# A two-layer graph block: o of the last eight batches in SBUF, work of the last six moved between engines, and both ends in new orders

## The diff under test

The loop in the middle keeps its steps. Outside it:

- `add_bias` of the last eight batches writes o to a new SBUF tile `o_sb`; statistics, scaling and the addition of x read it there, and the projection after it waits for `o_made` in place of `t_made`.
- The factor 1 + gamma * rstd of the last six batches is computed by GpSimd, in place of ScalarE.
- The last six batches' u is squared and summed over 257 columns by ScalarE, in place of VectorE's statistics; the 257th column holds sqrt(D * EPS), for the epsilon.
- `xb` has 6 buffers in place of 8, and `x1_bias` 4 in place of 8.
- The written-out orders ahead of the loop and behind it are new on all four engines.

```diff
-    XR, PR, VR, BR, SR, OR = 4, 4, 8, 8, 8, 4
+    KEPT_O = B - 8
+    XR, PR, VR, BR, SR, OR = 4, 4, 8, 6, 8, 4
-        u_sb = sb("u_sb", [128, SR, D])
+        u_sb, u_squared = sb("u_sb", [128, SR, D + 1]), sb("u_squared", [128, 2, D + 1])
 # GpSimd
             def u_power(b):
-                pool.wait_ge(u_moments, b + 1)
+                pool.wait_ge(squares_made, b - ALONE + 1)
+            def o_factor(b):
+                pool.wait_ge(o_rstd_made, b + 1)
+                nc.gpsimd.tensor_scalar(o_mult[:, b % PR], gamma_b[:], o_rstd[:, b % SR], 1.0,
+                                        ALU.mult, ALU.add).then_inc(last_mult_made, 1)
 # ScalarE
+            def u_squares(b):
+                if b == ALONE:
+                    act.wait_ge(last_set, 1)
+                if b >= ALONE + 2:
+                    act.wait_ge(squares_made, b - ALONE - 1)
+                act.wait_ge(u_made, b + 1)
+                nc.scalar.activation(u_squared[:, b % 2], u_sb[:, b % SR], ACT.Square, scale=float(D) ** -0.5,
+                                     accum_out=tu_mv[:, (b + LATE) % 8, 1, 1:2]).then_inc(squares_made, 1)
 # VectorE
+            def o_of(b):
+                return o_sb[:, b % PR] if b >= KEPT_O else w_bank[:, 0:D]
             def add_bias(b):
-                nc.vector.tensor_tensor(w_bank[:, 0:D], w_bank[:, 0:D], b_proj_c[:], ALU.add).then_inc(o_made, 1)
+                nc.vector.tensor_tensor(o_of(b), w_bank[:, 0:D], b_proj_c[:], ALU.add).then_inc(o_made, 1)
             def scale_o(b):
-                dve.wait_ge(o_mult_made, b + 1)
-                nc.vector.tensor_tensor(w_bank[:, 0:D], w_bank[:, 0:D], o_mult[:, b % PR], ALU.mult).then_inc(o_scaled, 1)
+                if b < ALONE:
+                    dve.wait_ge(o_mult_made, b + 1)
+                else:
+                    dve.wait_ge(last_mult_made, b - ALONE + 1)
+                nc.vector.tensor_tensor(o_of(b), o_of(b), o_mult[:, b % PR], ALU.mult).then_inc(o_scaled, 1)
 # TensorE, start
+            scores_of(0, 2)
             values_of(0)
-            scores_of(0, 2)
...
 # TensorE, end
-            pe.wait_ge(t_made, 61)
-            project_whole(61)
...
+            pe.wait_ge(o_made, 61)
+            project_whole(61)
 # VectorE, the last steps
             add_x1(61)
-            u_statistics(60)
             normalise_t(63)
-            u_statistics(61)
-            u_aggregate(60)
-            u_aggregate(61)
             add_x1(62)
-            u_statistics(62)
-            u_aggregate(62)
             add_x1(63)
-            u_statistics(63)
-            u_aggregate(63)
```

More of the change, by code:

```diff
@@ L251, in _ @@
             normalise_probs(0, 0)
-            add_beta(1)
+            add_beta(0)
+            x_t_low(3)
             normalise_probs(1, 0)
             x_t_high(4)
-            x_t_low(3)
+            add_beta(1)
+            add_beta(2)
             normalise_probs(0, 1)
             normalise_probs(1, 1)
-            add_beta(2)
-            o_power(0)
+            x_t_high(5)
             normalise_probs(0, 2)
[L261 to L269, removed]
             add_beta(3)
             add_beta(4)
+            o_power(0)
+            normalise_probs(1, 2)
+            x_t_low(4)
+            normalise_probs(1, 3)
+            normalise_probs(0, 3)
+            tu_power(0)
+            o_power(1)
+            bias_x1(0)
             normalise_probs(0, 4)
+            normalise_probs(1, 4)
             tu_power(1)
@@ L291, in _ @@
                 normalise_probs(0, t - 1)
+            x_t_high(31)
+            add_beta(55)
+            bias_x1(51)
+            tu_power(52)
+            o_power(53)
             normalise_probs(1, 55)
[L293 to L296, removed]
             normalise_probs(0, 56)
             x_t_low(31)
+            o_power(54)
+            tu_power(53)
             normalise_probs(1, 56)
-            tu_power(53)
-            o_power(54)
+            add_beta(56)
@@ L302, in _ @@
+            add_beta(57)
+            normalise_probs(0, 57)
+            normalise_probs(1, 57)
             bias_x1(52)
-            normalise_probs(0, 57)
-            add_beta(55)
-            normalise_probs(1, 57)
+            normalise_probs(0, 58)
             bias_x1(53)
-            add_beta(56)
+            add_beta(58)
+            o_power(55)
             tu_power(54)
-            o_power(55)
             normalise_probs(1, 58)
-            add_beta(57)
-            add_beta(58)
-            normalise_probs(0, 58)
+            add_beta(59)
@@ L314, in _ @@
+            normalise_probs(1, 59)
             bias_x1(54)
+            add_beta(60)
+            tu_power(55)
             o_power(56)
-            tu_power(55)
-            add_beta(59)
-            add_beta(60)
+            normalise_probs(0, 59)
             bias_x1(55)
             o_power(57)
-            normalise_probs(0, 59)
-            normalise_probs(1, 59)
             tu_power(56)
+            normalise_probs(1, 60)
+            add_beta(61)
             normalise_probs(0, 60)
+            bias_x1(56)
@@ L325, in _ @@
             o_power(58)
-            bias_x1(56)
+            normalise_probs(1, 61)
             tu_power(57)
-            normalise_probs(1, 60)
+            o_factor(58)
+            add_beta(62)
+            normalise_probs(0, 61)
+            bias_x1(57)
             o_power(59)
-            normalise_probs(0, 61)
+            o_factor(59)
             tu_power(58)
-            bias_x1(57)
-            add_beta(61)
-            normalise_probs(1, 61)
+            normalise_probs(1, 62)
+            normalise_probs(0, 62)
@@ L335, in _ @@
             bias_x1(58)
+            tu_power(59)
             o_power(60)
[L337 to L341, removed]
+            o_factor(60)
+            normalise_probs(0, 63)
+            bias_x1(59)
             normalise_probs(1, 63)
             t_power(60)
-            normalise_probs(0, 63)
+            o_power(61)
+            o_factor(61)
+            bias_x1(60)
+            o_power(62)
@@ L345, in _ @@
+            o_factor(62)
             add_beta(63)
-            o_power(62)
-            bias_x1(59)
             t_power(61)
-            bias_x1(60)
-            bias_x1(61)
             t_power(62)
             o_power(63)
+            o_factor(63)
             u_power(58)
+            bias_x1(61)
+            u_power(59)
             t_power(63)
-            u_power(59)
+            u_power(60)
             bias_x1(62)
+            u_power(61)
             bias_x1(63)
-            u_power(60)
@@ L466, in _ @@
+            exps(0, 1)
+            exps(3, 1)
+            evict_values(3)
+            evict_k_or_q(3)
+            exps(2, 1)
             proj_high_part()
             evict_probs(0, kq_bank, 0)
+            evict_values(4)
+            exps(0, 2)
             evict_probs(1, v_bank, 0)
-            exps(3, 2)
-            exps(0, 2)
+            exps(2, 2)
+            evict_k_or_q(4)
             o_high_part(0)
             exps(1, 2)
-            evict_k_or_q(4)
             evict_values(5)
+            evict_probs(0, kq_bank, 1)
@@ L475, in _ @@
+            exps(2, 3)
+            exps(1, 3)
+            evict_probs(1, v_bank, 1)
+            exps(3, 2)
             exps(0, 3)
-            evict_probs(0, kq_bank, 1)
-            evict_probs(1, v_bank, 1)
+            evict_k_or_q(5)
             exps(3, 3)
             o_factor(0)
-            exps(2, 2)
+            evict_probs(0, kq_bank, 2)
+            gnn_high_part()
+            evict_values(6)
             o_high_part(1)
-            exps(1, 3)
-            evict_k_or_q(5)
-            evict_values(6)
@@ L485, in _ @@
-            exps(2, 3)
-            evict_probs(0, kq_bank, 2)
+            exps(3, 4)
+            exps(0, 4)
+            evict_k_or_q(6)
             evict_probs(1, v_bank, 2)
-            gnn_high_part()
-            o_factor(1)
-            exps(0, 4)
+            exps(2, 4)
+            evict_probs(0, kq_bank, 3)
+            o_high_part(2)
             exps(1, 4)
             evict_values(7)
-            evict_k_or_q(6)
-            o_high_part(2)
-            exps(2, 4)
+            o_factor(1)
@@ L552, in _ @@
             evict_probs(0, kq_bank, 56)
+            normalise_u(50)
+            o_factor(54)
+            evict_values(60)
+            exps(1, 58)
             o_high_part(55)
-            o_factor(54)
-            exps(1, 58)
-            evict_values(60)
             exps(0, 58)
+            evict_probs(1, v_bank, 56)
+            evict_k_or_q(60)
             y_high_part(53)
-            evict_k_or_q(60)
-            evict_probs(1, v_bank, 56)
             exps(3, 58)
+            evict_values(61)
@@ L562, in _ @@
             evict_probs(0, kq_bank, 57)
+            exps(2, 58)
+            exps(3, 59)
             exps(1, 59)
-            exps(2, 58)
-            o_high_part(56)
-            evict_values(61)
             exps(0, 59)
+            exps(2, 59)
```

(292 more changed lines are left out.)

300 lines of the change are left out of this document (125 added, 175 removed).

## The computation

```python
def layernorm(x, eps=1e-5):                      # no gain, no bias
    return (x - mean(x)) / sqrt(var(x) + eps)

def reference(x, adj, w_qkv, w_proj, b_proj, gamma, beta, weight, bias):   # x: 64 x 128 x 256
    q, k, v = split_heads(x @ w_qkv)             # 8 heads of 32
    attn = softmax(where(adj == 0, -inf, q @ k.T * 32 ** -0.5))
    o = (attn @ v) @ w_proj + b_proj
    ln = (o - mean(o)) / sqrt(var(o) + eps) * gamma + beta
    x1 = layernorm(x + o + ln)
    u = (adj @ x1) @ weight + bias
    return layernorm(x1 + u)
```

## Where the time went without the edit

| | before |
|---|---|
| time, median of 3 | 426.78 us |
| the profiled execution: its time / its span | 426.23 / 424.4 us |
| TensorE matmuls busy | 411.3 us (97%) |
| VectorE busy | 389.3 us (92%) |
| ScalarE busy | 391.2 us (92%) |
| GpSimd busy | 360.7 us (85%) |
| granted TensorE clock, mean | 0.998 |

### One profiled run, no edit

How to read it: one execution, slowest core, us unless ns; L and a number is a source line. 1 busy time by engine, 2 the same in 40 slices (tenths; PEclk the granted TensorE clock), 3 DMA queues, 4 the chain that set the end, 5 groups by cost and what they waited for, 6 DMA issues and landing times.

```text
span 424.4 us, 14858 instructions
## 1 busy us (share of the span) xinstructions
PE 411.3 (97%) x4736; PEld 378.9 (89%) x4736; DVE 389.3 (92%) x2004; ACT 391.2 (92%) x1544; POOL 360.7 (85%) x461
## 2 busy tenths in 40 slices
PE   9999999999999999999999999999999999999784
PEld 8788999999999999999999999999999999898663
DVE  3898999999999999999999999999999999999985
ACT  4899999999999999999999999999999999989874
POOL 5778798888899888889988888988888897886975
PEclk9999999999999999999999999999999999999999
DMA  8801121122222112222211222221222110010012
GB/s 239 246 26 52 52 77 53 38 76 76 64 76 76 47 46 75 77 64 77 74 38 56 76 76 64 76 70 39 60 78 70 44 52 15 21 33 25 2 39 100
DMA packets 24829, 28.09 MB, mean 66 GB/s; under 512 B 2224, under 2 KB 20656, under 8 KB 24752
## 3 DMA queue, kind: packets, MB, share of 16 engines
q1 hardware_dynamic: 24752, 27.14, 21.6%
HBM read 18.74 MB, written 8.39 MB: 64 GB/s over the span
## 4 chain that ended last, share of the span: by engine, by line
PE 78%; ACT 8%; DVE 6%; POOL 4%; issue 3%; POOLq 0%; DVEq 0%; ACTq 0%
PE v_bank L1092 18%; PE kq_bank L1092 18%; PE w_bank L1092 9%; PE s_bank L1133 7%; PE oy_bank L1151 7%; PE kq_bank L1141 6%; PE v_bank L1141 5%; PE oy_bank L1167 5%; ACT probs L375 5%; DVE s_bank L707 1%; ACT probs_t L397 1%; PE w_bank L1085 1%; DVE x L758 1%; POOL x_bias L233 1%; POOL probs L187 1%
## 5 line engine op out<-in xcount | busy, mean ns | idle before, releaser
L375 ACT ACTIVATE probs<-s_bank,neg_max 128x128 f32<-128x128 f32 x512 | 187.7, 399 | 3.0 <-DVE neg_max L707 2.9
L187 POOL TENSOR_TENSOR probs<-probs,row_inv 128x512 f32<-128x512 f32 x128 | 134.4, 1051 | 3.8 <-DVE row_inv L715 3.6
L707 DVE CUSTOM_DVE_ANT_0 s_bank<-s_bank,block_add 128x128 f32<-128x128 f32 x512 | 135.0, 312 | 1.8 <-PE s_bank L1133 1.7
L375 ACT ACTIVATION_READ_ACCUMULATOR probs<-s_bank,neg_max 128x1 f32 x512 | 122.5, 239 | 0.0
L209 POOL TENSOR_TENSOR tu_rstd<-tu_mv,minus_half 128x2 f32<-128x2 f32 x60 | 42.7, 711 | 36.0 <-DVE tu_mv L754 34.1
L707 DVE DVE_READ_ACCUMULATOR2_ANT neg_max<- 128x1 f32 x512 | 72.5, 142 | 0.0
L1092 PE MATMUL kq_bank<-xt_hi,wqkv_hi 128*128 128x256 f32 x248 | 55.8, 306 | 0.5 <-ACT probs_t L397 0.3
L1092 PE MATMUL kq_bank<-xt_hi,wqkv_lo 128*128 128x256 f32 x248 | 49.7, 282 | 0.0
L1092 PE MATMUL kq_bank<-xt_lo,wqkv_hi 128*128 128x256 f32 x248 | 49.6, 281 | 0.0
L241 POOL TENSOR_TENSOR xb<-x_in,beta_b 128x256 f32<-128x256 f32 x64 | 46.9, 735 | 2.5 <-DMA x_in<-in_x 2.5
L226 POOL TENSOR_TENSOR o_rstd<-o_mv,minus_half 128x1 f32<-128x1 f32 x64 | 39.3, 613 | 9.9 <-DVE o_mv L737 9.8
(11 more groups left out here) (98 smaller groups left out, 1166.2 us busy)
## 6 DMA issues: line engine op xcount, KB each, us to landing
xt_in<-in_x_cols SPq DMA_DIRECT2D x32, 256.0 KB, 3.6
x_in<-in_x SPq DMA_DIRECT2D x32, 256.0 KB, 2.9
result<-out_sb SPq DMA_DIRECT2D x64, 128.0 KB, 2.4
wqkv<-in_L_gnn_w_qkv SPq DMA_DIRECT2D x3, 256.0 KB, 3.3
wproj<-in_L_gnn_w_proj SPq DMA_DIRECT2D x1, 256.0 KB, 5.0
wgnn<-in_L_gnn_weight SPq DMA_DIRECT2D x1, 256.0 KB, 8.0
b_proj_b<-in_L_gnn_b_proj SPq DMA_DIRECT2D x1, 128.0 KB, 5.6
beta_b<-in_L_gnn_ln_beta SPq DMA_DIRECT2D x1, 128.0 KB, 5.6
```

What stands on the lines that cost most here:

```text
L187: nc.gpsimd.tensor_tensor(p, p, row_inv[:, b % SR, 2 * i:2 * i + 2, :, None].to_broadcast([128, 2, KC, N]), ALU.mult).then_inc(normed[i], 1)
L375: last = nc.scalar.activation(probs[:, b % PR, j, c], s_bank[j][:, D * (b % 2) + N * c:D * (b % 2) + N * c + N], ACT.Exp, bias=neg_max[:, ...
L707: last = nc.vector.tensor_tensor_reduce(out=s, in0=s, in1=block_add[:], scale=-SCALE, scalar=HUGE, op0=ALU.add, op1=ALU.min, accum_out=neg ...
```

## A guess before measuring

The prediction took TensorE, busy throughout the middle, to leave only the ends open to change: 426.8 us less 0.4 at the start and 1.6 in the tail gave 424.8 us, range 422.6 to 427.2 us.

## On the chip

New time over old: 1.006, so slower.

The changed kernel takes 428.08 us (median of 14 executions, 427.14 to 431.64), the kernel before 426.67 us (14, 425.93 to 427.06). The ratio, taken over all executions and not from the two medians, is 1.006, 95% interval 1.0033 to 1.0086: slower, by 0.6%.

What follows compares the result with a forecast made beforehand.

Steps and rivals of the forecast that it cites:

- The long middle stays as it is: Loop, 48 to 360 us: TensorE busy for 312.00 of 312.00 us, batches 8 to 57 unedited, so no change in time.
- The start: Ahead of the loop: scores issued before the values product, ScalarE up to 0.71 us earlier, some lost in queues; 0.4 us counted.
- The projection's bank is released at the bias addition: At the end: with o in SBUF the projection need not wait until x is added, but follows the bias addition.
- Three VectorE passes sooner, each about 0.43 us like the pass over u: At the end: the projection can start three VectorE passes earlier, each priced at about 0.43 us from the pass over u.
- Statistics of u moved off VectorE: At the end: six statistics passes over u, 6 x 0.43 = 2.6 us, leave VectorE for ScalarE.
- GpSimd's factors, taken at 0.73 us: Last six batches: six factors at about 0.73 us on GpSimd against 0.51 us on ScalarE, 1.3 us dearer in all.
- the prediction's strongest way to a slower end: GpSimd's in-order queue delivers last biases and powers 1.3 us late, nothing gained elsewhere: 428.1 us; slower by over 0.2%: chance 0.14.
- The last link to the store stays as long: Very end: the link from addition over variance and power to the store stays about as long.
- A quarter of the 6.6 us for which TensorE is idle in the tail: Last 14.4 us: of TensorE's 6.6 us idle, a quarter, 1.6 us, was expected back.

## Review

### Why the prediction was wrong

The main cause: on the last eight batches, VectorE's multiplication of o by its factor and its addition of x read both inputs from SBUF, and a pass that begins while GpSimd works on 256 or 512 columns ends only 0.27 to 0.29 us behind that operation. Busy us and mean ns of one, first in the kernel before, then in the changed one:

```profile
L741 DVE TENSOR_TENSOR w_bank<-w_bank,o_mult 128x256 f32<-128x256 f32 x9 | 3.9, 438 | 1.0 <-ACT o_mult L424 0.9
L746 DVE TENSOR_TENSOR t_sb<-w_bank,xb 128x256 f32<-128x256 f32 x9 | 3.8, 424 | 0.1
```

```profile
L772 DVE TENSOR_TENSOR o_sb<-o_sb,o_mult 128x256 f32<-128x256 f32 x8 | 6.1, 767 | 0.5 <-POOL o_mult L228 0.4
L777 DVE TENSOR_TENSOR t_sb<-o_sb,xb 128x256 f32<-128x256 f32 x8 | 5.4, 679 | 0.1
```

The sixteen passes took 8 x 0.767 + 8 x 0.679 = 11.6 us; at the durations from the bank (0.438 and 0.424) they would take 6.9 us. With them replaced by passes that read one SBUF operand (0.416 and 0.417 us), all else kept, the kernel took 424.27 us, against 427.7 us for the changed kernel's eight executions at a mean clock of 0.998 to 1.0 and 428.08 us for its median. And the kernel before, with o of the last eight batches in SBUF and two smaller buffer rings that nothing waited for, rose from 426.57 to 428.54 us.

Point by point:

- "The long middle stays as it is": it did, 312.00 of 312.00 us of TensorE again.
- The start, forecast to give 0.4 us: the first scores began 0.79 us earlier (9.10 against 9.89 us), and 0.61 us of it were left in the loop. Right in kind, and 0.2 us more than forecast.
- The projection's bank is released at the bias addition: that worked. In the last eight batches no projection waited for the addition of x in the trace after. But there was next to nothing to win by it, see the last point.
- "Three VectorE passes sooner, each about 0.43 us like the pass over u": here lies the step that failed and that the main cause hangs on. The pass over u that gave the 0.43 us has one input in SBUF; with o in SBUF the multiplication and the addition have two. They measured 0.77 and 0.68 us. The prediction counted what freeing the bank gives and put at nothing what the move does to the passes themselves, as if a pass cost the same wherever its inputs lie.
- Statistics of u moved off VectorE: six passes of 0.404 us and six aggregates of 0.180 us, 3.5 us, did leave it. But 11.6 - 6.9 = 4.7 us came, and the normalisation of t rose too, from a mean of 0.521 to 0.602 us over ten, 0.8 us. From 390 to 400 us VectorE was busy for 10.00 of 10 us, against 9.51 before.
- GpSimd's factors, taken at 0.73 us: they took 0.48 us, less than the 0.51 us on ScalarE. With the factors back on ScalarE the kernel took 427.89 us. So the prediction's strongest way to a slower end, late deliveries by GpSimd, was not the one that happened; that its 428.1 us is what was measured is luck.
- The last link to the store stays as long: it did. From the end of TensorE's last product to the end of the span it was 4.5 us before and 4.4 us after.
- A quarter of the 6.6 us for which TensorE is idle in the tail, 1.6 us, back: this term failed too; instead 1.5 us were lost behind the loop at the lower level. And the 6.6 us were misread. In the kernel before, 4.5 us of them lie behind TensorE's last product, and 2.0 us in three waits for u. None was idle time for the bank: TensorE's own products ran until 411.08 us, 0.12 us ahead of the projection that was to come sooner.

```profile
409.95 1.13 PE L1173 MATMUL v_bank<-wgnn_c,y_t 128*128 128x256 f32 x4
411.20 1.13 PE L1173 MATMUL w_bank<-wproj_c,o_t 128*128 128x256 f32 x4
...
414.50 1.13 PE L1173 MATMUL v_bank<-wgnn_c,y_t 128*128 128x256 f32 x4 [0.86 <-DVE u_sb L764]
...
416.68 1.13 PE L1173 MATMUL v_bank<-wgnn_c,y_t 128*128 128x256 f32 x4 [0.60 <-DVE u_sb L764]
...
418.82 1.10 PE L1173 MATMUL v_bank<-wgnn_c,y_t 128*128 128x256 f32 x4 [0.56 <-DVE u_sb L764]
```

In the changed kernel that projection started 0.40 us earlier (410.80 us), the last product 0.98 us later:

```profile
419.80 1.10 PE L1192 MATMUL v_bank<-wgnn_c,y_t 128*128 128x256 f32 x4 [0.56 <-DVE u_sb L795]
```

So 1.4 of the 1.5 us went between these two, most of it in the idle 1.50 us ahead of the third-last product with adj, where the kernel before has no wait. With the two-input passes replaced, the kernel took 424.27 us, near the forecast sum of 424.8 us, though it leaves the multiplication and the addition out. Its gain also came earlier than forecast: from 380 to 410 us TensorE was idle for 1.9 us, where it had been 3.7 us before.

The Trainium skill, in "SBUF — State Buffer", section "Who interferes with whom", states it so: "A DVE instruction with two SBUF inputs contends with a GpSimd instruction that reads SBUF", since the second input comes through a read interface that the two share, and whoever comes second waits for the other to finish. The trace agrees for GpSimd's wide operations: each of the eleven long passes ended 0.27 to 0.29 us behind the end of one, and the statistics passes, with one SBUF input, stayed at 0.42 us. It does not for powers on one or two columns, which read SBUF too: three two-input passes that ran beside one took 0.42 or 0.43 us.

A second effect adds 0.4 us to the median of the changed kernel (428.08 against 427.7 us). 9 of 23 executions of the changed kernel took 431.3 to 431.6 us at a mean granted clock of 0.985, and three more 429.2 to 429.9 us at 0.995; none of 39 executions of the kernel before did. With spare products in and behind the 1.5 us gap of TensorE ahead of the third-last product with adj, none of seven executions was above 428.14 us. The kernel with one-input passes, where that gap is 0.73 us, had none in six at those levels; with the factors back on ScalarE the gap was 1.11 us and two of five took 430.9 and 431.0 us. This points at TensorE's idle time near the end, but it rests on few executions: at 9 in 23, seven in a row without one come by chance about once in thirty. The spare products also lay in three places, so the gap alone is not shown to be the cause. No profile of an execution of the upper level was caught, so where the clock fell from 2.4 to 1.2 GHz, and which products ran slow, is argued and not seen. Of the gap's 1.50 us, 0.77 went with the two-input passes; what makes the remaining 0.73 us stays open.

What was not tried: keeping o out of the bank without SBUF. All eight banks are in use. Nor were the multiplication and the addition kept in full with one of their inputs in PSUM. The squares on ScalarE were not undone either; what they alone gave is not known.

### What to carry to other kernels

Before moving an operand from PSUM to SBUF to free a bank, look at what the other input of the pass is and whether GpSimd is busy beside it: the price of a VectorE pass with two SBUF inputs depends on GpSimd's schedule as well as on its element count (0.39 to 1.04 us here for the same 256 columns). And look at what the engine that is to gain was waiting for: the held bank cost 0.12 us here, as TensorE had other products to run. Take the price of a pass from a row with the same places of inputs, not just the same shape. And in the last microseconds, where TensorE already waits a lot, look at the mean clock of every execution: 9 of 23 executions here lay near 431.5 us, and the one in the profile at 427.1 us.

### What the runs showed of the hardware

- The blocked pass is not the sum of both operations. A pass of 0.43 us that began 0.01 us after a GpSimd addition of 0.73 us took 0.99 us, and ended 0.27 us behind it: 0.16 of its 0.43 us had passed by the time GpSimd was done.
- It goes the other way too. A GpSimd addition that began while VectorE's addition of x ran took 0.91 us in place of 0.73:

```profile
399.84 0.92 DVE L777 TENSOR_TENSOR t_sb<-o_sb,xb 128x256 f32<-128x256 f32 x1
...
400.45 0.91 POOL L242 TENSOR_TENSOR x_bias<-x,b_gnn_c 128x256 f32<-128x256 f32 x1
```

- A GpSimd power on one column did not hold a two-input pass: the pass lay inside it and took 0.43 us. Beside a power on two columns at 397.82 us it took 0.42 us.

```profile
415.07 0.55 POOL L223 TENSOR_TENSOR tu_rstd<-tu_mv,minus_half 128x1 f32<-128x1 f32 x1
415.14 0.43 DVE L772 TENSOR_TENSOR o_sb<-o_sb,o_mult 128x256 f32<-128x256 f32 x1 [0.36 <-POOL o_mult L228]
```

- Such a stall was to be seen before the change. The normalisation of t, from SBUF to SBUF, had a longest of three times its median in the kernel before. Where it was long near the end, it ended 0.15 us behind a wide GpSimd operation (403.17 against 403.02 us):

```profile
L758 DVE TENSOR_SCALAR x<-t_sb,tu_mv,tu_rstd x64: 372/408/1219, 31.4 to 417.0; 128x256 f32<-128x256 f32 x64
```

```profile
401.98 1.04 POOL L187 TENSOR_TENSOR probs<-probs,row_inv 128x512 f32<-128x512 f32 x1
...
402.25 0.92 DVE L758 TENSOR_SCALAR x<-t_sb,tu_mv,tu_rstd 128x256 f32<-128x256 f32 x1
```

The same section of the Trainium skill's "SBUF — State Buffer" counts `tensor_scalar` among the operations that can take the shared ports, when their operands meet certain conditions. The trace agrees, by the two rows above. A row with such a spread is a warning that a profile can give ahead of a change like this one.
